# The attention weights' low halves made by VectorE in slices of 512 columns

**Trace summary.** The page is one execution under the profiler, slowest core; times in us unless marked ns, Lnnn a source line. Parts: engine busy times, 40 slices in busy tenths (PEclk is TensorE's granted clock), DMA queues, the critical chain, the costliest instruction groups (busy, mean ns, idle before and its releaser), DMA issues.

```text
span 874.1 us, 16507 instructions
## 1 busy us (share of the span) xinstructions
PE 792.7 (91%) x6000; PEld 716.2 (82%) x6000; DVE 534.2 (61%) x1404; ACT 475.8 (54%) x1292; POOL 275.1 (31%) x483
## 2 busy tenths in 40 slices
PE   0398999999999999998388799999989999999998
PEld 0298999999999999997367688888888898888987
DVE  4855545546454545426587688765677766775565
ACT  2155444444544454543078488997635575666654
POOL 6363020201111110202133745555376053070060
PEclk9989999999999999999699699999999999999999
DMA  8253333241413142333402002000040000100000
GB/s 254 90 118 73 73 82 74 72 84 55 93 55 86 34 109 47 73 82 73 137 1 64 2 1 65 1 20 2 15 124 8 1 19 3 35 0 1 18 2 18
DMA packets 37505, 47.32 MB, mean 54 GB/s; under 512 B 4721, under 2 KB 32497, under 8 KB 37425
## 3 DMA queue, kind: packets, MB, share of 16 engines
q1 hardware_dynamic: 34608, 42.03, 19.1%
q0 software_dynamic: 944, 2.16, 1.0%
q10 hardware_dynamic: 1872, 2.08, 0.9%
HBM read 30.53 MB, written 15.73 MB: 53 GB/s over the span
## 4 chain that ended last, share of the span: by engine, by line
PE 37%; DVE 5%; POOL 4%; DMA 2%; ACT 2%; issue 1%; SPq 0%; ACTq 0%; DVEq 0%; POOLq 0%
PE mix_ring L1320 11%; PE mix_scores L1335 7%; PE mix_scores L1336 3%; PE mix_ring L1262 2%; PE mix_ring L1211 2%; PE mix_ring L1233 2%; PE mix_ring L1274 2%; PE mix_scores L1200 1%; PE mix_ring L1173 1%; POOL mix_bias_part L1142 1%; DMA mix_stage<-in_w 1%; PE mix_ring L1224 1%; ACT mix_probs L1377 1%; POOL mix_bias_sum L1144 1%; DMA mix_w_out<-in_w_mix_out 1%
## 5 line engine op out<-in xcount | busy, mean ns | idle before, releaser
L454 POOL TENSOR_SCALAR attn_probs<-attn_probs,attn_inverse 128x128 f32<-128x128 f32 x128 | 47.8, 374 | 288.3 <-DVE attn_inverse L744 280.5
L1570 DVE TENSOR_TENSOR mix_hid_lo<-mix_gelu,mix_hid_hi 128x512 fp32r<-128x512 f32 x96 | 80.5, 840 | 68.2 <-ACT mix_hid_hi L1430 67.4
L1335 PE MATMUL mix_scores<-mix_w,mix_hid_hi 128*128 128x384 f32 x384 | 115.9, 359 | 0.4 <-DVE mix_hid_lo L1570 0.3
L1426 ACT ACTIVATE mix_gelu<-mix_ring,mix_b 128x512 f32<-128x512 f32 x96 | 65.7, 684 | 86.4 <-PE mix_ring L1320 79.6
L1336 PE MATMUL mix_scores<-mix_w,mix_hid_lo 128*128 128x192 f32 x384 | 96.5, 251 | 0.0
L1102 POOL TENSOR_SCALAR mix_probs<-mix_probs,mix_inverse 128x128 f32<-128x128 f32 x192 | 73.5, 403 | 65.9 <-DVE mix_inverse L1528 65.9
L613 ACT ACTIVATE attn_probs<-ps_scores,attn_neg_max 128x128 f32<-128x128 f32 x128 | 45.2, 366 | 77.8 <-DVE attn_neg_max L740 77.8
L1335 PEld LDWEIGHTS mix_scores<-mix_w,mix_hid_hi 128*128 128x128 f32 x384 | 72.2, 188 | 5.8 <-DVE mix_hid_lo L1570 1.6
L1336 PEld LDWEIGHTS mix_scores<-mix_w,mix_hid_lo 128*128 128x128 f32 x384 | 73.1, 190 | 3.3
L1377 ACT ACTIVATE mix_probs<-mix_scores,mix_neg_max 128x128 f32<-128x128 f32 x192 | 67.6, 389 | 1.9 <-DVE mix_neg_max L1520 1.8
L1142 POOL TENSOR_SCALAR mix_bias_part<-mix_b,mix_gates 128x192 f32<-128x192 f32 x64 | 38.4, 614 | 94.7 <-DVE mix_gates L1606 93.6
(11 more groups left out here) (292 smaller groups left out, 2373.7 us busy)
## 6 DMA issues: line engine op xcount, KB each, us to landing
v_rows<-attn_v_flat SPq DMA_DIRECT2D x16, 768.0 KB, 3.3
attn_v_rows<-v_rows SPq DMA_DIRECT2D x128, 96.0 KB, 3.7
mix_stage<-in_w SPq DMA_DIRECT2D x5, 576.0 KB, 5.8
mix_stage<-in_w SPq DMA_DIRECT2D x10, 192.0 KB, 3.2
mix_stage<-in_w SPq DMA_DIRECT2D x5, 384.0 KB, 4.3
attn_stage_main<-in_w_qkv SPq DMA_DIRECT2D x2, 768.0 KB, 6.8
h_rows<-hin SPq DMA_DIRECT2D x8, 192.0 KB, 2.0
mix_h<-h_rows SPq DMA_DIRECT2D x4, 384.0 KB, 4.9
```

The lines of the kernel that those rows point to most:

```text
L454: last = nc.gpsimd.tensor_scalar(probs[:, n, j, :], probs[:, n, j, :], inverse[:, n, j:j + 1], float(D) ** -0.5, ALU.mult, ALU.mult)
L1335: nc.tensor.matmul(ps_out[:, b, 0:2 * D], hid_hi[:, i % 3, tile], w2[:, c, :, :], start=c == 0, stop=False)
L1426: nc.scalar.activation(gelu[:, i % 2, :], ring[:, bank("L1", i), :], ACT.Gelu, bias=b1[:, f * HC + c:f * HC + c + 1]).then_inc(chunk_read, 1)
L1570: nc.vector.tensor_tensor(hid_lo[:, i % 3, :], gelu[:, i % 2, :], raw(hid_hi[:, i % 3, :]), ALU.subtract).then_inc(lo_ready, 1)
```

**Old kernel.**

| | before |
|---|---|
| runs, us | 874.78 median (873.38 to 875.99) |
| profiled execution: span, us | 874.1 |
| TensorE busy, us | 792.7 (91%) |
| VectorE busy, us | 534.2 (61%) |
| ScalarE busy, us | 475.8 (54%) |
| GpSimd busy, us | 275.1 (31%) |
| DMA queues' share: hardware (SyncE) | 19.1% |

**Computes.**

```python
emb = token_emb[ids] + type_emb[type_ids] + pos_emb
h = norm(emb, 1e-12) * gamma + beta
x = _layernorm(h)                       # per row, 192 wide
qkv = x @ W_qkv + b_qkv                 # W_qkv: 192 x 4608, queries, keys, values of 1536 each
...
h = h + softmax(q @ k.T) / 192 ** 0.5 @ v @ W_proj + b_proj
...
```

**Change tried.** VectorE makes all low halves, each in three slices of 512 columns (steps L0 to L8: values, keys, queries). TensorE waits per slice. The keys' weights are loaded and rounded before the queries'. On the queues of ScalarE the loads of biases and of one norm's rows go behind the rounding of the values' weights. GpSimd's memsets go ahead of its second gather.

```diff
-WAY_IN = A0..A8 + " N0 N1 N2 N3 N4 N5 X0 W0 V0 V1 V2 Q0 Q1 " + " ".join(f"A{EMBED_PARTS + i} Q{2 + 2 * i} Q{3 + 2 * i}" ...) + " Q20 Q21 Q22 Q23"
+WAY_IN = (A0..A8 + " N0 N1 N2 N3 N4 N5 L0 X0 W0 L1 L2 V0 L3 V1 L4 V2 L5 Q0 Q1 L6 Q2 Q3 L7 Q4 Q5 L8 "
+          + " ".join(f"A{EMBED_PARTS + i} Q{6 + 2 * i} Q{7 + 2 * i}" ...))
...
             sp.wait_ge(token_rows[0], 16 * UNIT)
+            load_weights(W_K)
             load_weights(W_Q)
-            load_weights(W_K)
...
             gather(0)
-            gather(1)
+            for tail in (q_tail, k_tail):
+                nc.gpsimd.memset(tail[TAIL:P, :, :], 0.0).then_inc(tails_padded, 1)
+            pool.wait_ge(tails_padded, 2)
...
-            weight_lows(W_V)
-            for tail in (q_tail, k_tail):
-                nc.gpsimd.memset(tail[TAIL:P, :, :], 0.0).then_inc(tails_padded, 1)
-            pool.wait_ge(tails_padded, 2)
-            weight_lows(W_K)
+            gather(1)
             for unit in range(2, UNITS):
                 gather(unit)
...
-                if slot < 0 and s == 0:
-                    pe.wait_ge(weights_lo[W_K if is_k else W_Q], 1)
+                if slot < 0 and s % (VCUT // P) == 0:
+                    pe.wait_ge(weights_lo[W_K if is_k else W_Q], s // (VCUT // P) + 1)
...
-                if slot < 0 and i == 0:
-                    pe.wait_ge(weights_lo[W_V], 1)
+                if slot < 0:
+                    pe.wait_ge(weights_lo[W_V], s + 1)
...
+            weight_his(W_V)
             act.dma_start(b_qk ...); act.dma_start(b_v ...); act.dma_start(b_proj ...)
...
-            weight_his(W_V)
-            weight_his(W_Q)
-            turns({..., "W": lambda *_: weight_his(W_K)})
+            weight_his(W_K)
+            turns({..., "W": lambda *_: weight_his(W_Q)})
...
-            def query_lows(turn, i, slot, hi, source):
-                dve.wait_ge(weights_hi[W_Q], 1)
-                main_lo_of(nc.vector, W_Q)
-                tail_lo_of(nc.vector, W_Q).then_inc(weights_lo[W_Q], 1)
+            def weight_lows(turn, i, slot, hi, source):
+                of, cut = divmod(i, VCUTS)
+                w, cols = (W_V, W_K, W_Q)[of], slice(cut * VCUT, (cut + 1) * VCUT)
+                main_hi, main_lo, stack = keep["w_qkv"][w]
+                main, tail = stage[w]
+                dve.wait_ge(weights_hi[w], 1)
+                nc.vector.tensor_tensor(main_lo[:, cols], main[:, cols], raw(main_hi[:, cols]), ALU.subtract)
+                nc.vector.tensor_tensor(stack[TAIL:P, cols], tail[:, cols], raw(stack[0:TAIL, cols]), ALU.subtract).then_inc(weights_lo[w], 1)
```

More of the change, by code:

```diff
@@ L255, in attention @@
         HIS_OF = {"X": 2}
-        WAY_IN = " ".join(f"A{i}" for i in range(EMBED_PARTS)) + " N0 N1 N2 N3 N4 N5 X0 W0 V0 V1 V2 Q0 Q1 " + " ".join(f"A{EMBED_PARTS + i} Q{2 + 2 * i} Q{3 + 2 * i}" for i in range(EMBED_PARTS)) + " Q20 Q21 Q22 Q23"
+        WAY_IN = (" ".join(f"A{i}" for i in range(EMBED_PARTS)) + " N0 N1 N2 N3 N4 N5 L0 X0 W0 L1 L2 V0 L3 V1 L4 V2 L5 Q0 Q1 L6 Q2 Q3 L7 Q4 Q5 L8 "
+                  + " ".join(f"A{EMBED_PARTS + i} Q{6 + 2 * i} Q{7 + 2 * i}" for i in range(EMBED_PARTS)))
         TURN = """S0 +N0 +N1 S1 +N2 I0 V3 +N3 +N4 +N5 V4 I1 V5 T0 S2 +X0 S3 T1 I2 M0 R0 +Q0 I3 +Q1 -Z0 +Q2 +Q3 -Z1 +Q4 +Q5 -Z2 M1 R1 T2 T3 -Z3
@@ L320, in attention @@
         ident_ready, low_ready = sem("ident_ready"), sem("low_ready")
-        pool_main = [sem(f"pool_main{i}") for i in range(3)]
         setup_step = Signal(sem("setup_step"), 0)
@@ L332, in attention @@
         W_Q, W_K, W_V = range(3)
[L334 to L340, removed]
         last_v = lambda i, more: [slot for kind, n, slot, _, _ in plan(TURN, more)[0] if (kind, n) == ("V", i)][0]
@@ L637, in _ @@
                 act.dma_start(keep["norm"][row][:, :], dram[name].to_broadcast([P, D])).then_inc(keep["ln1_loaded"], 16)
-            weight_his(W_V)
-            weight_his(W_Q)
-            turns({"S": exps, "X": split_x, "T": turned_probs, "Q": take_qk, "R": take_mains, "W": lambda *_: weight_his(W_K)})
+            weight_his(W_K)
+            turns({"S": exps, "X": split_x, "T": turned_probs, "Q": take_qk, "R": take_mains, "W": lambda *_: weight_his(W_Q)})
         @block.vector
@@ L777, in finish @@
                 nc.vector.tensor_tensor(h[:, t, :], out_of(b), h[:, t, :], ALU.add).then_inc(out_read.sem, 1)
-            turns({"A": embed_first, "B": embed_next, "W": query_lows, "N": norm, "S": row_max, "I": invert, "V": biased_v, "X": split_x, "Q": take_qk, "R": take_tails, "F": finish, "Z": mixer_norm})
+            turns({"A": embed_first, "B": embed_next, "L": weight_lows, "N": norm, "S": row_max, "I": invert, "V": biased_v, "X": split_x, "Q": take_qk, "R": take_tails, "F": finish, "Z": mixer_norm})
 def mixer_and_feed_forward(nc, keep, dram):
```

**Predicted.** The prediction took TensorE to bound the turns that follow, so the start's gain is kept: 7.9 + 4.5 + 2 - 1.5 + 1 = about 14 us less, giving 861 us, range 856.5 to 866.

**Outcome.** Change in run time: -1.2%.

The changed kernel takes 864.5 us (median of 4 runs, 862.64 to 866.48) against 874.61 us of the kernel before beside it: a ratio of 0.9884, with a 95% interval of 0.9863 to 0.9904. That is 10.1 us less; 861 us were forecast. The profiled execution has a span of 862.5 us.

The account below looks back on a forecast made before the run.

Parts of the forecast that it names:

- The embedding's held instructions give 7.9 us: Before TensorE's first instruction: VectorE's first embedding pair falls from 7.01 to about 0.7 us, a two-column instruction from 1.74 to 0.17.
- Loads and gathers in another order give 1 us: At the start: token rows land 1 to 2 us sooner, but loads and gathers meet the keys' weights; 1 us in all.
- The wait of 4.5 us between values and keys closes: TensorE between values and keys: VectorE makes the first key slice while values are multiplied, so the 4.5 us gap closes.
- Some 2 us come back from the clock: TensorE after the gap between values and keys: clock granted at 0.50 for 4.5 us; without the gap some 2 us return.
- VectorE's longer list costs about 1.5 us of TensorE's waits: Same stretch: VectorE gets about 7 us more work, the keys' tails empty the ring late; TensorE waits about 1.5 us.
- Kept to the end: The turns after the start: the sum of about 14 us stays to the end, since TensorE bounds those turns.

**Why the prediction was right in its direction and 3.5 us too low in its time.**

The main cause of the 10.1 us (874.61 to 864.5 us) is that GpSimd no longer subtracts while VectorE embeds the first rows: VectorE's first two embedding instructions, held up by the subtractions before, fell by 6.3 us. In a version of the changed kernel that took 861.21 us, giving the low halves of the values' weights (weight minus its rounded half) back to GpSimd raised the time to 866.16 us, and the first transposes came 5.8 us later. So 5.0 us are shown by an experiment on that cause; the rest of the gain is in the main read from the traces, step by step below.

- *The embedding's held instructions give 7.9 us.* Right: VectorE's first two embedding instructions fell together from 7.01 to 0.75 us, a small one behind them, which stood beside a memset that now comes earlier, from 1.74 to 0.17, in sum 7.8 us. The Trainium skill, "SBUF — State Buffer", section "SBUF: two separate sides", says of the SBUF ports that VectorE and GpSimd share that they are an exclusive lock, held for a whole instruction, and that the loser fully blocks. The traces agree: with the subtractions back on GpSimd, a two-column instruction that takes 0.17 us took 3.09 us and ended at 15.52 us, 0.02 us after GpSimd's.
- *Loads and gathers in another order give 1 us.* Near: the token rows landed 2.2 us sooner, and the keys' weights, landing at 20.5 us, took back 0.9 us through ScalarE, which rounds them ahead of splitting the first rows. With the loads of the biases and of the norm's rows put ahead again the kernel took 867.23 us, 2.7 us more.
- *The wait of 4.5 us between values and keys closes.* Right: the keys' first matmul starts 0.23 us after the values' last one, 13.6 us sooner than before.
- *Some 2 us come back from the clock.* Not kept. The keys ran at the full granted clock (1.00), but a new wait of 5.03 us stood between keys and queries, and behind it TensorE was granted 0.53 for 3.6 us, as it had been granted 0.50 for 4.5 us behind the wait of 4.49 us that closed. With the new wait cut to 1.51 us the clock stayed at 1.00. The Trainium skill, "TensorE: Matmul & The Clock Gate", Part 1, puts it that "the default state is throttled, and activity releases the throttle"; these rows agree.
- *VectorE's longer list costs about 1.5 us of TensorE's waits.* This is the step that failed: it cost 5.03 us between keys and queries, and 0.9 us more ahead of the first scores (a wait of 1.55 us in place of 0.63). Of the 13.6 us by which the keys started sooner, 7.9 were left at the scores. The forecast took VectorE's subtractions at their length alone and did not ask what GpSimd, freed of its subtractions, would do at that hour. It came to the mixer's weights 29.5 us sooner (33.94 against 63.45 us), beside four of VectorE's subtractions for the queries' weights that then took 5.87 us in place of 2.76: 3.1 us. With those mixer operations moved to the end of GpSimd's list the wait between keys and queries was 1.51 us, the one ahead of the scores 1.54 us, and the kernel took 861.21 us. So VectorE's list by itself costs about 2.4 us by these rows (1.51, and 1.54 less 0.63); the collision is most of the rest.
- *Kept to the end.* Right: at the first transposed probabilities of the first turn (attention over the first 256 tokens) the changed kernel is 10.2 us ahead, and 10.1 us at the end. But 2.3 of these came from something that was not counted: before, the mixer's operations had held VectorE in the first turn, where two instructions over two columns took 1.33 and 1.30 us in place of 0.17. From the first scores to the first transposed probabilities it was 10.2 us before and 7.9 after; with the mixer's operations at the end of GpSimd's list it was 7.9 too, and in the kernel before with the values alone given to VectorE, where they stayed in the first turn, 10.7. Without these 2.3 us the time would by this estimate have been near 867 us, above the 866 at which the forecast's range ended. That it came to lie within the range is luck in part.

So the collision of GpSimd with VectorE was taken from the embedding and from the first turn, and a smaller one was made among the subtractions for the queries. With VectorE's order alone changed, so that it took the last 64 rows of the keys out of the ring before its last slice of the queries' weights, the kernel took 862.71 us, and the wait went from the keys' end to the scores, 3.66 us. The keys matter too: the kernel before, with the values alone given to VectorE, started its transposes 8.1 us sooner but took 872.09 us (875.64 for the kernel before beside it), since both pieces of a value slice took 3.8 us in place of 0.69 beside GpSimd's subtractions for the keys.

**What to carry to other kernels.**

When work leaves GpSimd, look up what follows it in GpSimd's list and where that lands: it moves ahead by that work and by the waits that went with it, and may stand beside VectorE's critical instructions. Here the four subtractions were 14.6 us long, and what followed came 29.5 us sooner. In the timeline, suspect a VectorE instruction to be held, not slow, when it is far longer than its sisters and ends with one of GpSimd's (0.02 us after, for instructions over two columns) or about its own length later (0.53 to 0.56 us after, for slices that take 0.69); move the one off the other's path before counting its length. Count an early start only up to the next wait that VectorE's own list sets.

**What the runs showed of the hardware.**

Not every VectorE instruction is held. In the kernel before, sums that read PSUM and one SBUF tile took their usual 0.69 us in the middle of a GpSimd subtraction (36.92 us, beside 35.89 to 40.22), while the second unit's pair of embedding instructions, which read two SBUF tiles, took 3.96 us in place of 0.75 beside the end of that subtraction and the next one (40.30 to 43.71):

```profile
36.92 0.69 DVE L736 TENSOR_TENSOR attn_v_flat<-ring,attn_b_v 128x512 f32<-128x512 f32 x1
...
39.97 3.96 DVE L663 SCALAR_TENSOR_TENSOR hin<-attn_step_up,attn_type_id,hin 128x192 f32<-128x192 f32 x2
```

A GpSimd memset, too, held the two-column TENSOR_SCALAR for 1.74 us in the kernel before, but not the sum of two SBUF tiles ahead of it, which took its usual 0.56 us inside the memset of 19.09 to 20.89 us. The Trainium skill, "GPSIMD Engine Reference", section "Specifications", names contention with VectorE instructions in a 2-port mode or with two SBUF inputs. For two inputs the traces agree beside GpSimd's subtractions, but not beside the memset: there the measured 0.56 us decides. The hold goes both ways: in the kernel before, a GpSimd subtraction that takes 3.42 us took 4.33 us from 35.89 us on, where VectorE had a subtraction of two SBUF tiles under way until 36.89.

The granted clock of a row did not show a slow start. Over the first value products the rows of both kernels read 1.00, yet from the second to the tenth product they started 0.43 us apart and the last four 0.23, at the same width. The narrower products of keys and queries start 0.12 us apart where the row reads 1.00 and 0.21 where it reads 0.50 or 0.53. In the kernel before with the values alone given to VectorE, too, the row behind the wait of 5.18 us reads 1.00 and the value products start 0.43 us apart.
